# The shared expert of a transformer block computed transposed, in nine early and three late units

### What is the reference?

```python
h = _layernorm(x) * (1 + ca) + sa
x = x + ga * attention(h)               # 16 heads of 16, causal, RoPE
h = _layernorm(x) * (1 + cb) + sb
x = x + gb * ffn(h)

def ffn(x):                             # N = 1024 tokens, 256 channels
    probs = softmax(x @ gate_w.T)       # 8 experts
    topk_vals, topk_idx = top_k(probs, 2)
    h = silu(x @ w1[e].T) * (x @ w3[e].T)        # H = 176
    y = sum over the two experts: val * (h @ w2[e].T)
    hs = silu(x @ sw1.T) * (x @ sw3.T)           # shared expert, HS = 352
    return y + hs @ sw2.T
```

### What does the change do?

The shared expert is now computed with its weights stationary and the 256 tokens of a batch moving, so the hidden values come out transposed and need no turn before the second product. Its 352 hidden rows are cut in chunks of 128, 128 and 96: a unit is one chunk for one batch, with twelve matmuls of 256 columns for the first product and six of 256 for the second, which gathers both tiles of the batch in one bank. Nine units (three batches) stand at steps 64 to 69 and 74 to 76, three (the last batch) after the experts; the experts start at step 81 (before 82). The early units use the banks of the query scores. Five late weight parts are moved from after the last scores to steps 50 to 62, and the four parts of the experts' second weights to steps 64 to 70, with the low part subtracted on GpSimd instead of VectorE. The shared expert's second weights are one part and no longer two. The gate's product goes to another bank, and back pieces of batches 1, 2 and 3 have tables of their own with changed steps.

```diff
+BACK_SECOND = {**BACK_AT, "rank": 40, "send0": 41, "send1": 42, "send2": 43, "send3": 43}
+BACK_THIRD = {**BACK_AT, "n_turn1": 26, "proj1": 28, "stats": 29, "norm": 30, "h2_turn": 33, "gate": 34, "g_turn": 35,
+              "route": 35, "rank": 37, "send0": 39, "send1": 39, "send2": 41, "send3": 41}
+BACK_LAST = {"y_out0": 10, "y_out1": 18, "spread": 18, "y_turn0": 19, "n_turn0": 20, "y_turn1": 21, "proj0": 21,
+             "n_turn1": 22, "proj1": 23, "stats": 23, "norm": 24, "h2_turn": 26, "gate": 27, "g_turn": 28,
+             "route": 28, "rank": 30, "send0": 30, "send1": 30, "send2": 31, "send3": 31}
...
-JOBS = STEPS * B + 4
+JOBS = STEPS * B
 
 W13_COLS = KC * 2 * HIDDEN
 W13_EARLY = 5
 PARTS_W = [("w13", slot, None) for slot in range(W13_EARLY)] + \
-          [("w2s", k, range(EXPERTS, WAYS)) for k in range(2)] + \
+          [("w2s", 0, None)] + \
           [("w13", slot, None) for slot in range(W13_EARLY, WAYS)] + \
           [("w2", k, range(q, q + 4)) for k in range(2) for q in range(0, EXPERTS, 4)]
-EARLY_W = W13_EARLY + 2
+EARLY_W = W13_EARLY + 1
+LATE_W = EARLY_W + WAYS - W13_EARLY
 POOL_LAST = [0, 2, 5]
 DVE_LAST = [i for i in range(NTILES) if i not in POOL_LAST]
-NJOBS = NTILES * SHARED + ETILES
-LATE = 1
-
-
-def shared_half(n):
+CHUNKS = [(0, P), (P, P), (2 * P, SHARED * HIDDEN - 2 * P)]
+SH = len(CHUNKS)
+EARLY_B = 3
+EARLY_SHARED = EARLY_B * SH
+NJOBS = B * SH + ETILES
+EXPERTS_AT = JOBS + 17
+
+
+def shared_unit(n):
 
     late = n - ETILES
-    return n if n < (NTILES - LATE) * SHARED else late if late >= (NTILES - LATE) * SHARED else None
+    return n if n < EARLY_SHARED else late if late >= EARLY_SHARED else None
 
 
 def expert_tile(n):
 
-    return n - (NTILES - LATE) * SHARED if shared_half(n) is None else None
-
-
-LAST = JOBS + NJOBS + 3
+    return n - EARLY_SHARED if shared_unit(n) is None else None
+
+
+def job_step(n):
+
+    if n < EARLY_SHARED:
+        return JOBS + n + (4 if n >= 3 * SH else 0)
+    return EXPERTS_AT + n - EARLY_SHARED
+
+
+LAST = job_step(NJOBS - 1) + 4
...
-    return -5 + 8 * n if n < EARLY_W else STEPS * B + 1 + 2 * (n - EARLY_W)
+    if n < EARLY_W:
+        return -5 + 8 * n
+    return STEPS * 3 + 2 + 3 * (n - EARLY_W) if n < LATE_W else STEPS * B + 2 * (n - LATE_W)
 
 
 def pieces(step):
 
     for stage, tables in (("max", [MAXIMA_AT] * B), ("front", [FRONT_FIRST, FRONT_SECOND] + [FRONT_AT] * (B - 2)),
-                          ("back", [BACK_AT] * (B - 1) + [BACK_LAST])):
+                          ("back", [BACK_AT, BACK_SECOND, BACK_THIRD, BACK_LAST])):
...
-A_TURN = turns("qkv0", "qkv1", "proj0", "proj1")
-B_TURN = turns("qkv0", "qkv1", "gate")
-
-
-def program(nc, x, c_t, wmod, wqkv, wproj, gate, w13, w2, ident, mask, rope, ltri, iota, dest, out):
+A_TURN = turns("qkv0", "qkv1", "proj0", "proj1", "gate")
+B_TURN = turns("qkv0", "qkv1")
...
+        def up_bank(n):
+
+            unit_n = shared_unit(n)
+            return SQ[n % 2] if unit_n is not None and unit_n < EARLY_SHARED else ST[n % 2]
+
+        def turned(n):
+
+            return sum(expert_tile(k) is not None for k in range(n + 1))
 
         def jobs_at(step, lag):
 
-            n = step - JOBS - lag
-            return [n] if 0 <= n < NJOBS else []
-
-        NS = (NTILES - LATE) * SHARED
+            return [n for n in range(NJOBS) if job_step(n) + lag == step]
+
+        def parts_ready(engine, count):
+
+            engine.wait_ge(S["part_ready"], min(count, LATE_W))
+            if count > LATE_W:
+                engine.wait_ge(S["late_ready"], count - LATE_W)
...
+                    if name == "part" and b >= LATE_W:
+                        pool.wait_ge(S["part_hi"], b + 1)
+                        _, raw, (hi, lo) = part_views(b)
+                        G.tensor_tensor(lo, raw, hi.bitcast(F32), ALU.subtract).then_inc(S["late_ready"], 1)
...
-                        i, half = divmod(shared_half(n), SHARED)
-                        if half == SHARED - 1:
-                            pool.wait_ge(S["shared_out"], i + 1)
-                            G.tensor_tensor(x_sb[:, i, :], x_sb[:, i, :], shared_y[:, i % 2, :], ALU.add)\
-                             .then_inc(S["shared_added"], 1)
+                        b, chunk = divmod(shared_unit(n), SH)
+                        if chunk == SH - 1:
+                            pool.wait_ge(S["shared_out"], b + 1)
+                            mine = x_sb[:, TILES * b:TILES * (b + 1), :]
+                            G.tensor_tensor(mine, mine, shared_y, ALU.add).then_inc(S["shared_added"], 1)
...
+                    if expert_tile(n) is None:
+                        size = CHUNKS[shared_unit(n) % SH][1]
+                        nc.scalar.activation(gated[0:size, n % 2, :], up_bank(n)[0:size, 0:T], ACT.Silu)\
+                          .then_inc(S["gated_ready"], 1)
+                    else:
+                        nc.scalar.activation(gated[:, n % 2, 0:HIDDEN], ST[n % 2][:, 0:HIDDEN], ACT.Silu)\
+                          .then_inc(S["gated_ready"], 1)
                 for n in jobs_at(step, 1):
-                    act.wait_ge(S["w_full"], n + 1)
                     if n >= 2:
                         act.wait_ge(S["down_full"], n - 1)
+                    if expert_tile(n) is None:
+                        size = CHUNKS[shared_unit(n) % SH][1]
+                        act.wait_ge(S["hid_ready"], n + 1)
+                        nc.scalar.copy(hid_s[0][0:size, n % 2, :], hid[0:size, n % 2, :]).then_inc(S["hid_hi"], 1)
+                        continue
...
+                        size = CHUNKS[shared_unit(n) % SH][1]
+                        low(hid_s[1][0:size, n % 2, :], hid[0:size, n % 2, :], hid_s[0][0:size, n % 2, :])\
+                            .then_inc(S["hid_split"], 1)
...
+                        VE.tensor_tensor(shared_y, BB[:, :].rearrange("p (t n) -> p t n", t=TILES),
+                                         gb_bc[:, b, :].unsqueeze(1).to_broadcast([P, TILES, C]), ALU.mult)\
...
             def job_up(n):
                 j = expert_tile(n)
-                if n == 0:
-                    pe.wait_ge(S["p_exp"], B * HEADS)
-                    pe.wait_ge(S["part_ready"], EARLY_W)
                 if n >= 2:
                     pe.wait_ge(S["hid_ready"], n - 1)
                 if j is None:
-                    i = shared_half(n) // SHARED
-                    pe.wait_ge(S["t_free"], T_TURN["back", "h2_turn", i // TILES] + 1)
-
-                    def lhs(part, k):
-                        return h2(part, i // TILES)[:, k, i % TILES * P:(i % TILES + 1) * P]
-                else:
-                    if j == 0:
-                        pe.wait_ge(S["experts_ready"], 2)
-                    ways.append(nc.tensor.value_load(e_of[0:1, j:j + 1], min_val=0, max_val=EXPERTS - 1))
-                    pe.wait_ge(S["xt_ready"], j + 1)
-
-                    def lhs(part, k):
-                        return xt_p[part][:, j % XT, k, :]
-                three(ST[n % 2][:, 0:2 * HIDDEN], lhs, lambda part, k: up_weights(n, part, k), KC).then_inc(S["u_full"], 1)
+                    if n == 0:
+                        pe.wait_ge(S["sq_free"], B * STEPS)
+                        pe.wait_ge(S["part_ready"], EARLY_W)
+                    b, chunk = divmod(shared_unit(n), SH)
+                    pe.wait_ge(S["t_free"], T_TURN["back", "h2_turn", b] + 1)
+                    lo, size = CHUNKS[chunk]
+                    for w in range(2):
+
+                        def weights(part, k):
+                            at = (2 * k + w) * SHARED * HIDDEN + lo
+                            return arena_p[part][:, at:at + size]
+                        last = three(up_bank(n)[0:size, w * T:(w + 1) * T], weights, lambda part, k: h2(part, b)[:, k, :], KC)
+                    last.then_inc(S["u_full"], 1)
+                    return
+                if j == 0:
+                    pe.wait_ge(S["p_exp"], B * HEADS)
+                    pe.wait_ge(S["experts_ready"], 2)
+                    parts_ready(pe, len(PARTS_W))
+                ways.append(nc.tensor.value_load(e_of[0:1, j:j + 1], min_val=0, max_val=EXPERTS - 1))
+                pe.wait_ge(S["xt_ready"], j + 1)
+
+                def up_weights(part, k):
+
+                    lo = SHARED * W13_COLS + k * 2 * HIDDEN
+                    return arena_p[part][:, lo:][:, bass.ds(ways[j] * W13_COLS, 2 * HIDDEN)]
+                three(ST[n % 2][:, 0:2 * HIDDEN], lambda part, k: xt_p[part][:, j % XT, k, :], up_weights, KC)\
+                    .then_inc(S["u_full"], 1)
...
             def job_turn(n):
+                if expert_tile(n) is None:
+                    return
                 pe.wait_ge(S["hid_ready"], n + 1)
-                if n >= 2:
-                    pe.wait_ge(S["hid_split"], n - 1)
-                else:
-                    pe.wait_ge(S["sq_free"], B * STEPS)
+                pe.wait_ge(S["hid_split"], n - 1)
                 for k in range(2):
```

(132 more changed lines are left out.)

43 lines of the change are left out of this document (18 added, 25 removed).

### What does the profiler show before the change?

The page is one execution under the profiler, slowest core; times in us unless marked ns, Lnnn a source line. Parts: engine busy times, 40 slices in busy tenths (PEclk is TensorE's granted clock), DMA queues, the critical chain, the costliest instruction groups (busy, mean ns, idle before and its releaser), DMA issues.

```text
span 289.3 us, 5529 instructions
## 1 busy us (share of the span) xinstructions
PE 226.9 (78%) x1709; PEld 187.0 (65%) x1709; DVE 195.9 (68%) x566; ACT 123.7 (43%) x288; POOL 72.3 (25%) x90
## 2 busy tenths in 40 slices
PE   5988685959877979597869439868979999999600
PEld 2552463848756867386647229757969999999600
DVE  6664858576777896678645267969766777775366
ACT  4344621424653455254525334473442555555300
POOL 6021110001110120231032100535211445444572
PEclk9599998699999999599979656997995999999955
DMA  6999714962873017224223111342361144420093
GB/s 180 366 337 333 207 57 113 266 234 80 247 208 93 0 44 203 84 75 105 78 27 103 54 50 50 88 138 51 102 159 52 55 129 118 127 77 34 3 315 121
DMA packets 29974, 37.33 MB, mean 129 GB/s; under 512 B 4068, under 2 KB 24805, under 8 KB 29947
## 3 DMA queue, kind: packets, MB, share of 16 engines
q1 hardware_dynamic: 24234, 28.89, 34.4%
q0 software_dynamic: 1872, 4.23, 4.2%
q10 hardware_dynamic: 3840, 3.86, 4.1%
HBM read 16.60 MB, written 14.86 MB: 109 GB/s over the span
## 4 chain that ended last, share of the span: by engine, by line
PE 44%; DVE 24%; DMA 10%; issue 8%; SPq 5%; ACT 4%; POOL 3%; POOLq 0%; ACTq 0%; DVEq 0%
PE ST L1057 9%; PE A L1057 5%; PE Y L1057 4%; DVE rowmax L861 3%; SPq L427 3%; PE TB L1057 3%; PE Y L1110 3%; PE SQ L1096 2%; DMA rows<-in_wqkv 2%; DMA arena_hi<-m_lo 2%; PE ST L1077 2%; PE SQ L1235 2%; PE ST L1026 2%; PE BB L1057 2%; DVE st L713 2%
## 5 line engine op out<-in xcount | busy, mean ns | idle before, releaser
L592 ACT ACTIVATE PR<-ST 128x384 f32<-128x384 f32 x64 | 30.8, 490 | 30.9 <-PE ST L1077 30.3
L861 DVE TENSOR_REDUCE rowmax<-SQ 128x2 f32<-128x256 f32 (+1 forms) x64 | 34.4, 551 | 13.4 <-PE SQ L1096 13.2
L1096 PE MATMUL SQ<-arena_lo,arena_hi 126*128 126x256 f32 (+1 forms) x128 | 30.2, 323 | 0.0
L545 POOL DMA_INDIRECT ys<-V,target x23 | 22.4, 973 | 27.2 <-DVE target L1009 23.3
L1077 PE MATMUL ST<-arena_hi,arena_lo 128*128 128x256 f32 (+1 forms) x128 | 28.9, 309 | 0.0
L508 POOL DMA_INDIRECT xs<-rows,slot x16 | 16.6, 1037 | 36.2 <-DVE slot L828 32.6
L1092 PE MATMUL SQ<-mask_b,ident_b 128*128 128x256 bf16 x64 | 19.1, 298 | 6.1 <-DVE rowmax L861 4.2
L671 ACT ACTIVATE ra<-ST 128x176 f32<-128x176 f32 x39 | 12.4, 318 | 25.6 <-PE ST L1057 25.5
L520 POOL TENSOR_TENSOR ra<-ra,rb 128x256 f32<-128x256 f32 x8 | 7.8, 969 | 59.1 <-DVE rb L906 59.1
L1077 PEld LDWEIGHTS ST<-arena_hi,arena_lo 128*128 128x128 f32 x128 | 21.3, 209 | 1.2
L1096 PEld LDWEIGHTS SQ<-arena_lo,arena_hi 126*128 126x128 f32 x128 | 21.7, 212 | 0.0
(11 more groups left out here) (239 smaller groups left out, 665.4 us busy)
## 6 DMA issues: line engine op xcount, KB each, us to landing
wstage<-in_w SPq DMA_DIRECT2D x14, 352.0 KB
xs<-gb_bc SPq DMA_DIRECT2D x9, 520.0 KB, 9.2
xs<-gb_bc ACTq DMA_DIRECT2D x7, 520.0 KB, 4.1
PR<-xs SPq DMA_DIRECT2D x19, 130.0 KB, 2.1
arena_hi<-qk_hi SPq DMA_DIRECT2D x16, 128.0 KB, 2.8
arena_lo<-qk_hi SPq DMA_DIRECT2D x16, 128.0 KB, 2.7
spread<-mods SPq DMA_DIRECT2D x4, 384.0 KB, 3.7
wstage<-in_wmod SPq DMA_DIRECT2D x1, 1024.0 KB, 6.7
```

What stands on the lines that cost most here:

```text
L545: G.indirect_dma_start(out=ys[:, :], out_offset=bass.IndirectOffsetOnAxis(ap=target[:, j % XR:j % XR + 1], axis=0), in_=yrow[:, j % YR, :] ...
L592: nc.scalar.activation(PR[:, n % PSLOTS, :], ST[n % 2][:, 0:3 * P], ACT.Exp, scale=D ** -0.5)\
L861: VE.tensor_reduce(rowmax[:, t, col:col + 2], src, AX.X, ALU.max).then_inc(S["sq_free"], 1)
L1096: last = M(bk[:, e, 0:(t + 1) * P], unit(0, b, c)[0:Q_ROWS, at + t * P:at + (t + 1) * P], unit(1, b, c)[0:Q_ROWS, at:at + (t + 1) * P], st ...
```

### How long did it take before?

| | |
|---|---|
| median of 3 runs | 289.53 us (289.15 to 291.55) |
| profiled execution | 291.1 us |
| its span | 289.3 us |
| mean granted TensorE clock | 0.885 |
| PE busy | 226.9 us (78%) |
| DVE busy | 195.9 us (68%) |
| ACT busy | 123.7 us (43%) |
| POOL busy | 72.3 us (25%) |

### Faster or slower?

Run time went up by 1.7%.

The changed kernel takes 294.81 us (median of 4 runs, 293.10 to 297.23) against 290.54 us before (4 runs, 289.15 to 291.57): the ratio is 1.0169, with a 95% interval of 1.0108 to 1.0231. It is slower by 1.7%. The profiled execution took 293.1 us (span 291.3); that of before took 291.1 us (span 289.3). The two traces differ by 2.0 us, less than the medians; the trace of after is of the fastest of its four runs.

What follows compares the result with a forecast made beforehand. The prediction placed the effect in the handover from attention to the expert tiles, with the expert rhythm itself unchanged: 289.5 - 11 (experts earlier) + 2.5 (1.5 among the scores, 1 at the end) = 281 us, range 275.5 to 286.5.

Steps and rivals of the forecast that it cites:

- the rows would land 3 to 4 us earlier: Before the experts: scattered rows land at about 202.5 us, expert rhythm starts at about 211 instead of 222.3, 11 us off.
- 19 us of units against 27 us of halves: Before the experts: nine units at about 2.1 us each replace fourteen shared halves, 19 us against some 27 us.
- an earlier shared expert is worth something: After the last scores: the first units fill idle TensorE time from 159 to 167 us, where it was busy 4.29 us.
- the late weight part no longer stands behind the row loads: Before the experts: the last weight part, loaded from 208.73 for 4.25 us, leaves its place behind row loads in the queue.
- the five weight parts moved among the scores cost 1.5 us: Fourth batch's scores: five weight parts, moved there from the routing chain, add 1.5 us.
- the last units cost 1 us at the end: Kernel's end: two longer units (1.4 us up, before 0.98) ahead of the last expert's down product add 1 us.
- The strongest way to the other side: Last batch's chain: GpSimd's four subtractions, 15.5 us, hold it some 13 us, giving about 294 us; slower by over 1%: 0.04.

### Why was the prediction wrong?

The prediction gave 281 us, 8.5 less than before; measured were 294.81 us against 290.54, 1.7% slower, outside its range of 275.5 to 286.5.

The main cause of the loss: the last batch's routing chain (last score matmul to last cast of slots), which decides when the expert tiles can start, became 9.4 us longer, 47.6 us for 38.2, because the nine shared units and GpSimd's weight subtractions stand in its way. With five of the nine units (4 to 8) moved behind the last batch's ranking and the four subtractions back on VectorE, the kernel took 290.09 us, 0.9996 times the time before (0.9963 to 1.0029). Each move alone shortened the chain, by 3.4 us (the units, ratio 1.0169 to 1.0081) and 2.8 us (the subtractions, to 1.0107); of each alone the time's interval still overlaps that of the changed kernel. With all nine units moved away the chain was 41.0 us and the time 298.70, and with the subtractions on VectorE too 39.5 us and 295.49, a difference clear of the noise. So 5.3 to 6.6 of the 9.4 us are the units and 1.5 to 2.8 GpSimd, by which of the two is taken away first; the cause of the last 1.3 us is open.

Step by step:

- **That the rows would land 3 to 4 us earlier: this step failed, and with it the sum.** They landed 7 us later, at 213.06 against 206.1. The prediction set 19 us of units against 27 us of halves, with five weight parts fewer, and counted the difference as time off the chain. But only seven of the fourteen halves stood ahead of the last ranking's sums, some 13 us by its own price; the other seven ran behind them, beside the rows' scatter. All nine units now stand ahead of them, 19 us, so the work in that stretch grew. And each engine takes its steps in order, so what counts is what stands between one link and the next. The units stood in a row beside exactly the links of the last batch: its normalised output was ready at 171.8 us, and its turn came at 176.4, behind twelve matmuls (2.86 us, at a granted clock of half; 1.43 at full, the price that the prediction used) and six (1.28 us, 0.72 at full). Before, the same turn followed after 0.2 us.
- **Where the units stand was misread.** The description of the change, on which the prediction rests, had three of the nine at steps 74 to 76; the condition `n >= 3 * SH` that would put them there is never met, and all nine run at steps 64 to 72. This isn't what made it wrong: with the three units really at 74 to 76 the kernel took 299.53 us.
- **That an earlier shared expert is worth something, because TensorE was half idle after the last scores: wrong.** The halves that stood late before the change filled TensorE while rows were scattered and loaded (busy 11.95 of the 13 us from 197 to 210 us). The changed kernel has nothing left to do there: from 204.8 to 216 us TensorE is busy for 0.02 us. Work was moved from a hole into the chain.
- **That the late weight part no longer stands behind the row loads: right.** From the last cast of slots to the third expert's first product, where the experts' rhythm starts, it was 25.4 us before and 17.75 after. These 7.65 us are the gain of the change, from the load's move and from the halves that no longer stand there; the two were not told apart. The chain took 9.4.
- **That the five weight parts moved among the scores cost 1.5 us: not seen.** The last score matmul came at 158.0 us, before at 158.7; in the variants of the changed kernel it came between 158.7 and 161.5, so a small cost can't be excluded.
- **That the last units cost 1 us at the end: about right.** From the third expert's first product to the last expert's second it was 49.0 us for 48.3, with two groups of twelve matmuls at 1.43 us where groups of six took 0.97.
- **The strongest way to the other side**, that GpSimd's subtractions hold the last batch's inverse root and scatters and the time is about 294 us, named the right engine and the wrong mechanism; that its number lies near the measured 294.81 is luck. GpSimd's four subtractions took 10.2 us in all, not 15.5, and the last batch's inverse root was not held by them (the last ended at 188.9, the statistics were ready at 191.2). They cost the chain by stopping VectorE: an h_lo subtraction of 0.42 us took 2.05 us beside one of them, and 0.41 with them moved to VectorE.

### What carries over to other kernels?

When work is placed beside a chain of dependent links, count what stands in each engine's order between one link and the next, not the sum of work. Put independent work into a wait for data in flight (here the scattered rows, some 11 us from the last cast to their first turn), and only as much as it holds: five units of shared work lengthened it by 2 us, nine by 10. Before giving GpSimd an elementwise operation to relieve VectorE, look at what VectorE runs beside it: here 2.34 us on GpSimd instead of 1.22 on VectorE held single operations of the chain up by 0.7 to 2.1 us each.

### What did the runs show of the hardware?

A GpSimd subtraction of two SBUF tensors (88 x 1024, 2.34 us) kept VectorE's operation from ending before it did, large or small: a tensor_tensor with both inputs in SBUF (128 x 256) took 2.05 us for 0.42, a tensor_scalar on 128 x 2 took 2.10 us for 0.17. The two ended 0.28 and 0.02 us after GpSimd's operation. The Trainium skill, "SBUF — State Buffer", section "Who interferes with whom", says that VectorE with two SBUF inputs contends with a GpSimd instruction that reads SBUF, that tensor_scalar can enter modes that contend as well, and that the later one blocks fully; these traces agree, with 2.05 and 2.10 us.

An operation with one input in PSUM (SQ) was not held, in the same trace and beside the same GpSimd operation as one with both in SBUF that was:

```profile
178.22 2.38 POOL L555 TENSOR_TENSOR arena_lo<-wstage,arena_hi 88x1024 fp32r<-88x1024 f32 x1 [7.34 <-ACT arena_hi L700]
...
179.41 0.42 DVE L1030 TENSOR_TENSOR rb<-ra,SQ 128x256 f32<-128x256 f32 x1 [1.75 <-ACT ra L710]
...
179.74 1.14 DVE L791 TENSOR_TENSOR h_lo<-rb,h_hi 128x256 fp32r<-128x256 f32 x1
```

It works the other way too. The one GpSimd subtraction that started just behind a VectorE subtraction of SBUF tensors took 3.10 us instead of 2.34, by the timeline of the changed kernel:

```profile
162.19 0.89 DVE L791 TENSOR_TENSOR arena_lo<-wstage,arena_hi 128x704 fp32r<-128x704 f32 x1
...
162.23 3.10 POOL L555 TENSOR_TENSOR arena_lo<-wstage,arena_hi 88x1024 fp32r<-88x1024 f32 x1 [0.94 <-ACT arena_hi L700]
```

The transposed unit splits its hidden values from SBUF (h_lo<-rb,h_hi) where the half split them from PSUM (h_lo<-SQ,h_hi), so the change itself made this VectorE work open to being held.
